# A two-layer graph network on one core: 24 spare TensorE products behind each group of the walk, and edge rows loaded in other pieces

**Profile.** One profiled execution on the slowest core, in us unless ns is written; L12 is line 12 of the kernel. 1 busy time (PEld: TensorE's weight loads), 2 busy tenths in 40 slices (PEclk: granted clock), 3 DMA queues, 4 the chain that ended last, 5 costly groups with the idle time before them and its releaser, 6 DMA issues.

```text
span 4358.4 us, 29772 instructions
## 1 busy us (share of the span) xinstructions
PE 2507.0 (58%) x9336; PEld 2029.4 (47%) x9336; DVE 1344.4 (31%) x2733; ACT 494.3 (11%) x1296; POOL 3204.4 (74%) x3352
## 2 busy tenths in 40 slices
PE   1665555555555555555665555555555555555557
PEld 0544444444444444444554444444444444444445
DVE  6842244222222222222452222222222222222236
ACT  4300000000000000000370000000000000000016
POOL 2677777777777777777777777777777777777775
PEclk7888877888888888888888888888888888878879
DMA  8333333333333333333463333333333333333348
GB/s 265 100 102 110 105 98 98 105 105 105 105 105 105 105 105 105 105 105 105 140 178 106 105 105 105 105 105 105 105 105 105 105 106 105 105 105 105 105 127 285
DMA packets 228678, 507.51 MB, mean 116 GB/s; under 512 B 57345, under 2 KB 121213, under 8 KB 228519
## 3 DMA queue, kind: packets, MB, share of 16 engines
q0 software_dynamic: 159744, 436.42, 34.9%
q1 hardware_dynamic: 68775, 69.13, 4.9%
HBM read 466.84 MB, written 38.49 MB: 116 GB/s over the span
## 4 chain that ended last, share of the span: by engine, by line
POOL 68%; issue 22%; PE 4%; DVE 3%; DMA 2%; SPq 1%; ACT 1%; DVEq 0%; POOLq 0%; ACTq 0%
POOL rows L440 68%; PE mm_ps L610 3%; DMA rows<-in_x 1%; DVE bn_stats L848 1%; PE agg_ps L513 0%; ACT acc L637 0%; SPq L311 0%; DVE bn_mv L860 0%; DVE work L1073 0%; SPq L304 0%; DVE acc L1079 0%; SPq L324 0%; DMA rows<-node_rows,edge_ints 0%; DMA acc<-in_x 0%; DMA node_rows<-acc 0%
## 5 line engine op out<-in xcount | busy, mean ns | idle before, releaser
L440 POOL DMA_INDIRECT rows<-node_rows,edge_ints x3328 | 3184.5, 957 | 1040.9 <-issue 1012.9
L513 PE MATMUL agg_ps<-rows,onehot 128*128 128x257 f32 (+1 forms) x6304 | 2055.0, 498 | 1695.1 <-DMA rows<-node_rows,edge_ints 1695.1
L513 PEld LDWEIGHTS agg_ps<-rows,onehot 128*128 128x128 f32 x6304 | 1586.7, 258 | 2091.6 <-issue 1759.9
L999 DVE SCALAR_TENSOR_TENSOR acc<-agg_ps,in_first,acc 128x257 f32 (+1 forms) x394 | 191.0, 485 | 2903.4 <-PE agg_ps L513 2895.6
L893 DVE TENSOR_TENSOR onehot<-dst_all,lane_ps 128x1024 f32<-128x1024 f32 x394 | 476.3, 1209 | 1.5 <-issue 1.5
L686 ACT ACTIVATE acc<-mm_ps,vec 128x128 f32<-128x128 f32 x392 | 122.7, 364 | 2207.2 <-PE mm_ps L545 2207.2
L680 ACT COPY work<-tr_ps 128x256 f32<-128x256 f32 x196 | 73.0, 373 | 1495.1 <-PE tr_ps L536 1495.0
L545 PEld LDWEIGHTS mm_ps<-work,w_a 128*128 128x128 f32 x1568 | 205.2, 191 | 14.4 <-ACT work L680 4.5
L545 PE MATMUL mm_ps<-work,w_a 128*128 128x128 f32 x1568 | 207.2, 275 | 3.4 <-ACT work L680 3.4
L610 PE MATMUL mm_ps<-w_b,work 128*128 128x256 f32 x784 | 182.9, 397 | 38.6 <-DVE work L1073 19.7
L999 DVE SCALAR_TENSOR_TENSOR acc<-agg_ps,in_second,acc 128x257 f32 (+1 forms) x394 | 187.4, 476 | 0.0
(11 more groups left out here) (150 smaller groups left out, 464.6 us busy)
## 6 DMA issues: line engine op xcount, KB each, us to landing
rows<-node_rows,edge_ints POOLq DMA_INDIRECT x3328, 2.7
node_rows<-acc SPq DMA_DIRECT2D x28, 896.0 KB, 8.0
acc<-in_x SPq DMA_DIRECT2D x13, 896.0 KB, 10.3
rows<-in_x SPq DMA_DIRECT2D x13, 896.0 KB, 9.5
out<-acc SPq DMA_DIRECT2D x13, 896.0 KB
acc<-in_x SPq DMA_DIRECT2D x1, 768.0 KB
rows<-in_x SPq DMA_DIRECT2D x1, 768.0 KB
out<-acc SPq DMA_DIRECT2D x1, 768.0 KB
```

Of the source, the lines that this page charges most:

```text
L440: pool.indirect_dma_start(tile_of(slot, j, D), None, tables[layer][:, :], bass.IndirectOffsetOnAxis(src_all[:, g * G + j:g * G + j + 1], 0 ...
L513: mm = pe.matmul(agg_ps[g % 2][:, 0:width], onehot[:, g % 2, t, :], tile_of(g % R, t, width), start=(t == 0), stop=(t == G - 1))
L999: dve.scalar_tensor_tensor(to, agg_ps[g % 2][:, 0:width], lanes[:, g:g + 1], to, ALU.mult, ALU.add).then_inc(sums_added, 1)
```

**Starting point.**

| what | us |
|---|---|
| median of 3 runs | 4355.56 (4354.64 to 4356.62) |
| the profiled execution: its time | 4360.21 |
| the profiled execution: its span | 4358.4 |
| PE busy | 2507.0 (58%) |
| POOL busy | 3204.4 (74%) |
| DVE busy | 1344.4 (31%) |
| ACT busy | 494.3 (11%) |

**Task.**

```
def _gin_conv(x, src, dst, n, W1, b1, gamma, beta, W2, b2):
    agg = jax.ops.segment_sum(x[src], dst, num_segments=n)
    h = x + agg
    h = jax.nn.relu(_batchnorm(h @ W1 + b1, gamma, beta))
    return jax.nn.relu(h @ W2 + b2)

h = relu(layernorm(x))                       # x: 12500 x 256, float32
h = _batchnorm(h, g0, b0)
h = _gin_conv(h, src, dst, n, W1a, b1a, g1, bt1, W1b, b1b)
h = relu(h)
h = _gin_conv(h, src, dst, n, W2a, b2a, g2, bt2, W2b, b2b)
out = x + relu(h)
```

**Change tried.** Behind `sum_group(g)` PE runs 24 products of `ident` (128x128) by `bias_b[layer]` (128x256) into the bank `set_ps`, which nobody reads. It does so behind every group but the last of a layer, and but 20 groups of layer 0 in which `set_ps` is in use. The two edge lists, loaded before as two transfers of up to 128 rows and one short one each, are loaded as four pieces each; the transfers of `first_node` and `window_ends` are issued by ACT and no longer by SP.

```diff
+SET_TAKEN = [0, 1] + [g for at in PREP_AT for g in range(min(h for h in at if at[h] > SHIFTS + 2), max(at) + 3)]
+FILL = 24
...
-        EDGE_DMAS = 2 * (NC_G + 1) + 1 + 4
+        EDGE_PIECES = ((0, P), (P, 64), (P + 64, NG - 1 - P - 64), (NG - 1, 1))
+        EDGE_DMAS = 2 * len(EDGE_PIECES) + 1 + 4
...
             for of, to, width in ((dst, dst_int, GE + 1), (src, src_int, GE)):
-                for c in range(NC_G):
-                    n = min(P, NG - 1 - c * P)
-                    sp.dma_start(to[0:n, c, 0:width], edge_rows(of, c * P * GE, GE, n, width)).then_inc(edges_loaded, 16)
-                last = (NG - 1) % P
-                sp.dma_start(to[last:last + 1, NC_G - 1, 0:TAIL], edge_rows(of, (NG - 1) * GE, GE, 1, TAIL)
-                             ).then_inc(edges_loaded, 16)
-            sp.dma_start(first_node[:, :], dst[FIRST:FIRST + 1].partition_broadcast(P)).then_inc(edges_loaded, 16)
...
-            for to, of in ((window_ends[0:PLAIN, 0, :], ends_of(0, GE, PLAIN, GE - 1, 2)),
...
-                sp.dma_start(to, of, allow_slow_non_contiguous=True).then_inc(edges_loaded, 16)
+                for g, n in EDGE_PIECES:
+                    row, width_of = g % P, width if g + n < NG else TAIL
+                    sp.dma_start(to[row:row + n, g // P, 0:width_of], edge_rows(of, g * GE, GE, n, width_of)
+                                 ).then_inc(edges_loaded, 16)
...
+                def keep_clock():
+
+                    for _ in range(FILL):
+                        pe.matmul(set_ps[:, 0:D], ident[:, :], bias_b[layer][:, :], start=True, stop=True)
...
                         if g < NGR:
                             sum_group(g)
+                        if g < NGR - 1 and not (layer == 0 and g in SET_TAKEN):
+                            keep_clock()
...
         def _(act):
+
+            act.wait_ge(pool_consts, 1)
+            act.dma_start(first_node[:, :], dst[FIRST:FIRST + 1].partition_broadcast(P)).then_inc(edges_loaded, 16)
...
+                act.dma_start(to, of, allow_slow_non_contiguous=True).then_inc(edges_loaded, 16)
```

More of the change, by code:

```diff
@@ L278, in tile_of @@
             return rows[:, (slot * G + t) * RW:(slot * G + t) * RW + width]
-        EDGE_DMAS = 2 * (NC_G + 1) + 1 + 4
+        EDGE_PIECES = ((0, P), (P, 64), (P + 64, NG - 1 - P - 64), (NG - 1, 1))
+        EDGE_DMAS = 2 * len(EDGE_PIECES) + 1 + 4
+        LOW, REST, FULL = FIRST - REACH, P - PLAIN, NGR - 1 - P
         WINDOW_DMAS = (4, 4)
@@ L306, in _ @@
             for of, to, width in ((dst, dst_int, GE + 1), (src, src_int, GE)):
-                for c in range(NC_G):
-                    n = min(P, NG - 1 - c * P)
-                    sp.dma_start(to[0:n, c, 0:width], edge_rows(of, c * P * GE, GE, n, width)).then_inc(edges_loaded, 16)
-                last = (NG - 1) % P
-                sp.dma_start(to[last:last + 1, NC_G - 1, 0:TAIL], edge_rows(of, (NG - 1) * GE, GE, 1, TAIL)
-                             ).then_inc(edges_loaded, 16)
-            sp.dma_start(first_node[:, :], dst[FIRST:FIRST + 1].partition_broadcast(P)).then_inc(edges_loaded, 16)
[L315 to L319, removed]
-            for to, of in ((window_ends[0:PLAIN, 0, :], ends_of(0, GE, PLAIN, GE - 1, 2)),
-                           (window_ends[PLAIN:P, 0, :], ends_of(low, STRIDE, rest, WIN - 1, 2)),
-                           (window_ends[0:full, 1, :], ends_of(low + rest * STRIDE, STRIDE, full, WIN - 1, 2)),
-                           (window_ends[full:full + 1, 1, 0:1], ends_of(low + (rest + full) * STRIDE, STRIDE, 1, 1, 1))):
-                sp.dma_start(to, of, allow_slow_non_contiguous=True).then_inc(edges_loaded, 16)
+                for g, n in EDGE_PIECES:
+                    row, width_of = g % P, width if g + n < NG else TAIL
+                    sp.dma_start(to[row:row + n, g // P, 0:width_of], edge_rows(of, g * GE, GE, n, width_of)
+                                 ).then_inc(edges_loaded, 16)
             for c in range(LB - 1):
@@ L349, in _ @@
                 sp.dma_start(to[0:PLAIN, 0:width], edge_rows(of, 0, STRIDE, PLAIN, width)).then_inc(windows_loaded, 16)
-                sp.dma_start(to[PLAIN:P, 0:width], edge_rows(of, low, STRIDE, rest, width)).then_inc(windows_loaded, 16)
+                sp.dma_start(to[PLAIN:P, 0:width], edge_rows(of, LOW, STRIDE, REST, width)).then_inc(windows_loaded, 16)
             sp.wait_ge(windows_free, 1)
             for of, to, width in ((dst, win_dst, WIN + 1), (src, win_src, WIN)):
[L353 to L356, removed]
+                at_row = LOW + REST * STRIDE
+                sp.dma_start(to[0:FULL, 0:width], edge_rows(of, at_row, STRIDE, FULL, width)).then_inc(windows_loaded, 16)
+                at_row += FULL * STRIDE
+                sp.dma_start(to[FULL:FULL + 1, 0:E - at_row], edge_rows(of, at_row, STRIDE, 1, E - at_row)
                              ).then_inc(windows_loaded, 16)
@@ L625, in _, with ends_of @@
         def _(act):
+            act.wait_ge(pool_consts, 1)
+            act.dma_start(first_node[:, :], dst[FIRST:FIRST + 1].partition_broadcast(P)).then_inc(edges_loaded, 16)
+            def ends_of(at, step, n, apart, count):
+                return bass.AP(dst.tensor, dst.offset + at, [[step, n], [apart, count]])
+            at_row = LOW + REST * STRIDE
+            for to, of in ((window_ends[0:PLAIN, 0, :], ends_of(0, GE, PLAIN, GE - 1, 2)),
+                           (window_ends[PLAIN:P, 0, :], ends_of(LOW, STRIDE, REST, WIN - 1, 2)),
+                           (window_ends[0:FULL, 1, :], ends_of(at_row, STRIDE, FULL, WIN - 1, 2)),
+                           (window_ends[FULL:FULL + 1, 1, 0:1], ends_of(at_row + FULL * STRIDE, STRIDE, 1, 1, 1))):
+                act.dma_start(to, of, allow_slow_non_contiguous=True).then_inc(edges_loaded, 16)
             act.sem_inc(z_kept, 2)
```

**After the run.** The kernel now needs 35.1% more time.

The changed kernel takes 5884.31 us (median of 8 runs, 5880.71 to 5887.81) against 4355.1 us before (8 runs): ratio 1.351, 95% interval 1.3495 to 1.3525. That is 1,529 us more.

What follows compares the result with a forecast made beforehand. PE was taken to bound both walks at 14.3 us a group: walk 0 ends at 2,837 us, then 105 between walks, 2,806 for walk 1 and 137 tail give 5,885, less 5 for edge loads: 5,880 us, range 5,780 to 6,010.

Steps and rivals of the forecast that it cites:

- The main cause: In both walks, 24 added products need 10.0 us a group against about 4 us left on PE, so PE becomes the limit.
- The period: Walk time per group: 10.0 us products, 3.4 sum, 0.7 block products and 0.2 starts, 14.3 us.
- The clock: In the walks, PE hardly idle keeps the clock at 2.4 GHz; the sum's 16 passes shrink to about 3.4 us.
- The way named for a kernel that isn't slower: In the walks, spare products below 0.2 us each fit PE's gap; near 4,350 us; faster 0.01, within 0.2% 0.01.
- The edge loads: In the first 50 us, moving five transfers to ScalarE's queue saves 5 us.
- The stretch between the walks: After walk 0, GpSimd has nine unneeded groups and walk 1's first to gather: about 105 us to walk 1's first sum.
- start of the first walk: Before the first sums: the walk begins at 152 us, less 5 us from the edge loads, 147 us.
- first walk: Walk 0: 176 filled groups take 2,517 us and 21 others about 8 us each, 168 us; 2,685 us in all.
- second walk: Walk 1: 196 groups of 14.3 us plus 3 us, 2,806 us.
- tail: After the second walk: the tail stays 137 us.

**Why the time came out as predicted, and where steps missed.**

**The main cause held and is shown.** The prediction said that 24 float32 products of 256 columns need 10.0 us and don't fit the 4 us or so that PE has left in a group's period, so PE takes the walk over from GpSimd. That is what happened, and it is the whole loss: the first walk takes about 700 us longer than before and the second 849 us (2,676.6 and 2,818.5 us against 1,976.5 and 1,969.3), and 19 us of it come back at the start. With 24 products the time from one group to the next is 14.38 us, against 10.0 us at which GpSimd issues a group's eight gathers; PE is 97% busy and GpSimd waits 1,632 us for it. With the edge loads as changed, the kernel takes 4333.2 us with no spare products, 4336.4 us with 12, 4621.2 us with 16 and 5884.3 us with 24. The cost starts where PE's work for a group (3.47 us sum, 0.55 us block products, 0.43 us for each spare product) reaches GpSimd's 10.0 us. That is at about 14 products, an estimate from these figures, as only 12 and 16 ran. From 16 to 24 it is 158 us for each further one. That is close to 372 filled groups times 0.432 us = 161 us.

**The period** was forecast as 14.3 us (10.0 + 3.4 + 0.7 + 0.2); it is 10.36 + 3.47 + 0.55 = 14.38. The products were put 0.36 us too low, the rest 0.28 us too high.

**The clock** was forecast to stay at its upper level; the window from 3000 to 4000 us shows 1.00 against 0.81 before, and a sum's 16 passes fell from 5.23 us (1007.76 to 1012.99 us in the kernel before) to 3.47 us, from start to start. The way named for a kernel that isn't slower, spare products that run several times faster than the dense stage's, did not come: a pass of theirs took 0.216 us, and one of the dense stage of the kernel before 0.21 us. The higher clock made no kernel faster: with 12 products it is 1.00 in the walk, and the time is that of the kernel without any, as GpSimd issues its gathers at the same pace. All that it gave was room on PE. The 4 us of idle time before would hold 9 products of 0.43 us; as the sum became shorter, 12 fit.

**The edge loads were put down to the wrong cause.** The step said that only 5 us would come, from moving five small transfers to ScalarE's queue. With the changed edge loads and no spare products the kernel takes 4333.2 us against 4352.3 us before, 19.1 us less. And the cause was not the one named: with those transfers moved and the edge lists still in their old pieces the ratio to the kernel before is 1.0009 (0.9999 to 1.0018), with the lists in the new pieces and nothing moved it is 0.9958 (0.9945 to 0.9971). The two loads of 79 rows, one for each list, were the obstacle. While they run alone in the kernel before, from 26 to 30 us, the DMA engines move 26 GB/s at a share of 0.06; from 31.8 to 53.3 us DVE waits for x, and whatever is issued behind them is late. Cut into 64 and 15 rows, they let the same queue issue all edge transfers in 8.6 us (13.13 to 21.74). The trace of the kernel before already showed it: a one-row transfer of 2.1 KB takes 12.60 us to issue, from 22.82 us on, in a stretch at 26 GB/s.

**The stretch between the walks was put down to the wrong work.** The prediction counted nine leftover groups of gathers and one new one, 105 us. Measured, from the end of the last sum of one walk to the first of the next, are 120.6 us, and the chain runs elsewhere (start, duration, what, in the changed kernel):

```profile
2816.67 5.49 DVE bn_mv L874 x2
...
2824.92 87.75 PE mm_ps L610 x392
...
2913.48 4.05 DMA node_rows<-acc
```

The batch norm, the dense stage of 87.75 us and its last store come first, then eight gathers. GpSimd was done with the leftovers at 2906.9 us and waited 10.9 us for the store. The chain of the kernel before has the same dense stage in it:

```profile
2144.25 86.81 PE mm_ps L610 x392
...
2231.86 7.52 DMA node_rows<-acc
```

**So the total came out partly by luck.** Two steps had the wrong mechanism, and their errors cancel; so, nearly, do those of the rest:

| stage | forecast, us | measured, us | difference |
|---|---|---|---|
| start of the first walk | 147 | 132.4 | -15 |
| first walk | 2,685 | 2,676.6 | -8 |
| between the walks | 105 | 120.6 | +16 |
| second walk | 2,806 | 2,818.5 | +12 |
| tail | 137 | 132.7 | -4 |

In the first walk, 176 groups of 14.38 us take 2,531 us, which leaves 146 us for the 21 groups without spare products; the forecast had 168. Each of these errors is about 1% of the change or less. The 1,529 us rest on the period, which was forecast for the right reason.

**What to carry to other kernels.**

Before an engine is given work to keep it warm, divide the idle gap of the period by the measured time of one such piece at the clock that it will have: here 12 products fit, 16 and 24 don't, and about 14 is the limit by the estimate. And ask first whether that engine paces the stage; where another does, a higher clock buys nothing even if the work is free.

A transfer that takes long to issue can be held up by one ahead of it. Here four small transfers took 9.62 us to issue behind two loads of 79 rows, and 2.23 us on the same queue once these were cut in pieces. Look for a stretch in which the DMA share is low while a queue is busy, and at the row counts of the transfers issued just before.

**What the runs showed of the hardware.**

- The two 79-row transfers of 316 KB run at 26 GB/s and a DMA share of 0.06 from 26 to 30 us, in the kernel before and again with the spare products alone. That is one engine's worth of sixteen. Their packets of 4 KB show in the trace one behind another, 12 or 13 in every 2 us at 162 ns each, until 49 us in the kernel before. With 64 and 15 rows in place of 79, the DMA share is 1.05 and the rate 211 GB/s from 26 to 30 us. The Trainium skill, DMA: Bandwidth & Descriptors, section "Why a DMA increments its semaphore by 16 and not by 1", states that a transfer is spread over the largest number of engines up to 16 that divides the size of its slowest dimension on both sides, so over one for 127 partitions. 79 is prime, and by that rule it runs on one engine; the trace agrees with its share of 0.06.
- Issue time saved is not time gained: with `first_node` and `window_ends` moved to another engine's queue and the 79-row loads left, the second half of x was issued 8 us sooner, and DVE still got its first rows at 55.48 us, against 53.31 us in the kernel before. That x waits behind the 79-row loads on the one engine which they share fits this and was not shown.
- A float32 pass of 256 columns takes 0.216 us at a granted clock of 1.00 (2.4 GHz), back to back and with one stationary operand for all; with the repeated operand and the unread bank it was no cheaper than one of the dense stage (0.21 us). The Trainium skill, TensorE: Matmul & The Clock Gate, section "Wait — 56ns, not 53.3ns?", states that warm products start N / 2.4 GHz + 2.5 ns apart; with N = 512 that gives an estimate of 215.8 ns. The trace has 10.36 us for 48 passes, 215.8 ns each, so a pass of 256 float32 columns took what the section's formula gives for 512.
- No lower clock appeared in a long stretch of continuous load on this one core: the window from 3000 to 4000 us of the changed kernel, with PE busy all the time, has a granted clock of 1.00.
- 35,712 more PE instructions (17,856 passes and as many weight loads) didn't starve PE: it was busy 1000.00 of 1000.00 us in the window from 3000 to 4000 us.
